# One time axis for all three phases of a macaron block, in units of 512 tokens

### Which function is being tuned?

```python
x = x + 0.5 * ffn(layernorm(x))
x = x + attn(layernorm(x))
x = x + 0.5 * ffn(layernorm(x))

def ffn(x):                       # w1 (512, 128), w2 (128, 512)
    bw = lambda w: mean(abs(w), axis=1, keepdims=True) * sign(w)
    return gelu(x @ bw(w1).T + b1) @ bw(w2).T + b2

def attn(x):                      # 16 heads of width 8
    q, k, v = (x @ w.T for w in (q_w, k_w, v_w))
    lc = sigmoid(tanh(x @ cs_w1.T + cs_b1) @ cs_w2.T + cs_b2)
    lam = clip(sigmoid(decay_params) * (1 + 0.2 * lc[..., None]), 0, 0.9995)
    state = 0                     # per head 8 x 8
    for t in range(256):
        state = state * lam[t][..., None] + k[t][..., None] * v[t][:, :, None, :]
        y[t] = einsum('bhe,bhef->bhf', q[t], state)
    return y @ o_w.T
```

### Which lines change?

The program is written anew around one loop over steps g from -18 to 77, unrolled, in every engine. Steps 0 to 63 are the 64 scans, still 1,024 columns wide. Work on 16 units of 512 tokens hangs on the same axis: four steps after one another take a unit through a phase, each phase with an offset of its own, so that at one time the first feed-forward layer works on a later unit, the projections on the next ones, and the second feed-forward layer on an earlier one. In each step VectorE does the key-value product, then the unit work, then the scan; after it, in some steps, statistics.

With it come these changes. `down` takes the GELU output as it is, in full f32, with weights that hold their scale; the splits of the GELU output are gone. The normalising is done by ScalarE alone, the mean and variance by `bn_aggr` on VectorE. GpSimd clips the decay. TensorE puts out unit results through a ring of four banks of PSUM (`take` waits until the use four before it has been read). The output projection is in two parts: `head_sums` adds up over e for the 8 components, in tiles of 32 columns side by side, and `out_proj` multiplies the 128 rows that result by the permuted weights, with the tokens as rows of its result, which does away with a transpose. The state has 12 buffers in place of 4, and q is multiplied in place.

In the diff the names `pe`, `act`, `pool` and `dve` are TensorE, ScalarE, GpSimd and VectorE; p is the phase (0, 1, 2), u the unit.

```diff
+    UNIT = BANK
+    TILES = UNIT // P
+    NU = TOKENS // UNIT
+    BLK = 2 * UNIT
+    NB = NU // 2
+    SLOTS = 4
+    NS = 12
+    F1_IN, F1_HID, F1_DOWN, F1_OUT = -16, -15, -14, -13
+    P_IN, P_QK, P_V, P_C1, P_C2 = -10, -9, -8, -7, -6
+    F2_IN, F2_HID, F2_DOWN, F2_OUT = 14, 15, 16, 17
+    FIRST, LAST = F1_IN - 2, 4 * (NU - 1) + F2_OUT
+    def unit(g, offset):
+        u, left = divmod(g - offset, 4)
+        return u if left == 0 and 0 <= u < NU else None
+    def unit_y(g):
+        n, at = divmod(g - 9, 8)
+        return 2 * n + at // 2 if at in (0, 2) and 0 <= n < NB else None
+    def unit_o(g):
+        n, at = divmod(g - 11, 8)
+        return 2 * n + at // 4 if at in (0, 4) and 0 <= n < NB else None
...
+            def take(*key):
+                use = len(slot_of)
+                slot_of[key], count_of[key] = use % SLOTS, use // SLOTS + 1
+                if use >= SLOTS:
+                    pe.wait_ge(ring_free[use % SLOTS], use // SLOTS)
+                return ring[:, use % SLOTS, :]
...
+            def down(p, u):
+                dst = take("d", p, u)
+                if u == 0 and p == 0:
+                    pe.wait_ge(prep_act, 4)
+                for j in range(NJ):
+                    await_free(pe, "h", p, u, j)
+                    ins = nc.tensor.matmul(dst, w2T[:, j * D:(j + 1) * D], gelu[:, p // 2, j, :],
+                                           start=j == 0, stop=j == NJ - 1)
+                filled(ins, "d", p, u)
+            def spread_v(g):
+                n, f = divmod(g, E)
+                if f == 0:
+                    await_free(pe, "v", 2 * n)
+                    await_free(pe, "v", 2 * n + 1)
+                if g >= 2:
+                    pe.wait_ge(scan_done, g - 1)
+                for h in (0, 1):
+                    cols = slice(h * UNIT, (h + 1) * UNIT)
+                    ins = nc.tensor.matmul(work[:, f % 2, cols], pick_v[:, f % (E // 2), :],
+                                           v_parts[:, n % 2, f // (E // 2), cols], start=True, stop=True)
+                ins.then_inc(work_filled, 1)
+            def head_sums(u):
+                dst = take("y", u)
+                n = u // 2
+                for b in (0, 1):
+                    sel = pick_y[:, 1 - b:3 - b, :].rearrange("p a h -> p (a h)")
+                    for a in range(4):
+                        f = 4 * b + a
+                        pe.wait_ge(qS_done, n * E + f + 1)
+                        ins = nc.tensor.matmul(dst[32 * a:32 * (a + 1), :], sel, state[:, (n * E + f) % NS, half(u)],
+                                               start=b == 0, stop=b == 1, tile_position=(0, 32 * a))
+                filled(ins, "y", u)
+            def out_proj(u):
+                dst = take("o", u)
+                await_free(pe, "y", u)
+                for t in range(TILES):
+                    ins = nc.tensor.matmul(dst[:, t * P:(t + 1) * P], y_sb[:, u % 2, t * P:(t + 1) * P], o_wP[:],
+                                           start=True, stop=True)
+                filled(ins, "o", u)
...
+            for g in range(FIRST, LAST + 1):
+                s = g % 4
+                if 0 <= g + 1 < NB * E:
+                    spread_v(g + 1)
+                if s == 0:
+                    if (u := unit(g, F2_DOWN)) is not None:
+                        down(2, u)
+                    if (u := unit(g, F1_IN)) is not None:
+                        turn_in(0, u)
+                        if u == 0:
+                            prep_down()
+                            prep_attn()
+                    if (u := unit(g, P_V)) is not None:
+                        project("v", u)
+                elif s == 1:
+                    u1, u2, up, uy = unit(g, F1_HID), unit(g, F2_OUT), unit(g, P_C1), unit_y(g)
+                    if u1 is not None:
+                        hidden(0, u1, 0)
+                        hidden(0, u1, 1)
+                    if u2 is not None:
+                        turn_out(2, u2)
+                    if u1 is not None:
+                        hidden(0, u1, 2)
+                    if up is not None:
+                        project("c1", up)
+                    if u1 is not None:
+                        hidden(0, u1, 3)
+                    if uy is not None:
+                        head_sums(uy)
+                elif s == 2:
+                    if (u := unit(g, F1_DOWN)) is not None:
+                        down(0, u)
+                    if (u := unit(g, P_IN)) is not None:
+                        turn_in(1, u)
+                    if (u := unit(g, F2_IN)) is not None:
+                        turn_in(2, u)
+                    if (u := unit(g, P_C2)) is not None:
+                        project("c2", u)
+                else:
+                    u2, u1, up, uy, uo = unit(g, F2_HID), unit(g, F1_OUT), unit(g, P_QK), unit_y(g), unit_o(g)
+                    if uy is not None:
+                        head_sums(uy)
+                    if uo is not None:
+                        out_proj(uo)
+                    if u2 is not None:
+                        hidden(2, u2, 0)
+                        hidden(2, u2, 1)
+                    if u1 is not None:
+                        turn_out(0, u1)
+                    if u2 is not None:
+                        hidden(2, u2, 2)
+                    if up is not None:
+                        project("q", up)
+                    if u2 is not None:
+                        hidden(2, u2, 3)
+                    if up is not None:
+                        project("k", up)
...
+            def query(g):
+                n, f = divmod(g, E)
+                pool.wait_ge(scan_done, g + 1)
+                if f == 0:
+                    await_free(pool, "q", 2 * n)
+                    await_free(pool, "q", 2 * n + 1)
+                nc.gpsimd.tensor_tensor(state[:, g % NS, :], qT[:, n % 2, :], state[:, g % NS, :], ALU.mult
+                                        ).then_inc(qS_done, 1)
...
+            def normalise(p, u):
+                act.wait_ge(shift_done[p], u + 1)
+                if u >= 1:
+                    await_full(act, "in", p, u - 1)
+                for t in range(TILES):
+                    ins = nc.scalar.activation(xn[:, p, t, :], x_res[:, u * TILES + t, :], ACT.Identity,
+                                               bias=shift[:, p, t:t + 1], scale=rstd[:, p, t:t + 1])
+                ins.then_inc(xn_done[p], 1)
+            def split_v_hi(u):
+                src = await_full(act, "v", u)
+                if u >= 4:
+                    act.wait_ge(work_filled, (u // 2 - 1) * E)
+                for a in (0, 1):
+                    nc.scalar.copy(v_parts[0:P // 2, u // 2 % 2, a, half(u)], src[a * P // 2:(a + 1) * P // 2, :]
+                                   ).then_inc(v_hi_done, 1)
...
+            def split_v_lo(u):
+                src = await_full(dve, "v", u)
+                for a in (0, 1):
+                    dve.wait_ge(v_hi_done, 2 * u + 1 + a)
+                    ins = nc.vector.tensor_tensor(v_parts[P // 2:P, u // 2 % 2, a, half(u)],
+                                                  src[a * P // 2:(a + 1) * P // 2, :],
+                                                  v_parts[0:P // 2, u // 2 % 2, a, half(u)].bitcast(F32), ALU.subtract)
+                freed(ins, "v", u)
+            def key_value(g):
+                n, f = divmod(g, E)
+                dve.wait_ge(work_filled, g + 1)
+                if f == 0:
+                    await_free(dve, "k", 2 * n)
+                    await_free(dve, "k", 2 * n + 1)
+                nc.vector.tensor_tensor(work[:, f % 2, :], work[:, f % 2, :], kT[:, n % 2, :], ALU.mult
+                                        ).then_inc(kv_done, 1)
+            def scan(g):
+                n, f = divmod(g, E)
+                if f == 0:
+                    dve.wait_ge(lam_done, 2 * n + 2)
+                if g >= NS and (g - NS) % E in (0, 4):
+                    await_full(dve, "y", 2 * ((g - NS) // E) + 1)
+                dve.wait_ge(kv_done, g + 1)
+                nc.vector.tensor_tensor_scan(state[:, g % NS, :], lam[:, n % 2, :], work[:, f % 2, :], 0.0,
+                                             ALU.mult, ALU.add).then_inc(scan_done, 1)
...
+            for g in range(FIRST, LAST + 1):
+                s = g % 4
+                if 0 <= g < NB * E:
+                    key_value(g)
+                if s == 0:
+                    if (u := unit(g, F1_IN)) is not None:
+                        split_lo(0, u)
+                    if (u := unit(g, P_V)) is not None:
+                        split_v_lo(u)
+                    if (u := unit(g, F1_OUT + 1)) is not None:
+                        moments(1, u)
+                elif s == 1:
+                    if (u := unit(g, F2_OUT)) is not None:
+                        add_result("t", 2, u)
+                elif s == 2:
+                    if (u := unit(g, F2_IN)) is not None:
```

(223 more changed lines are left out.)

693 lines of the change are left out of this document (211 added, 482 removed).

### What does the profiler show before the change?

The page is one execution under the profiler, slowest core; times in us unless marked ns, Lnnn a source line. Parts: engine busy times, 40 slices in busy tenths (PEclk is TensorE's granted clock), DMA queues, the critical chain, the costliest instruction groups (busy, mean ns, idle before and its releaser), DMA issues. The chain is left out here.

```text
span 558.3 us, 5230 instructions
## 1 busy us (share of the span) xinstructions
PE 421.4 (75%) x1455; PEld 247.0 (44%) x1455; DVE 502.5 (90%) x702; ACT 272.8 (49%) x342; POOL 330.4 (59%) x177
## 2 busy tenths in 40 slices
PE   2787887777778878878788788687957867677794
PEld 2565665554325333334343333342523345555572
DVE  6699999985799999999999999999999489999963
ACT  3867667765434333432343334323402166777782
POOL 2466666663267485585674855756747465666662
PEclk9979889999798989989989999999788888999998
DMA  8400000000000000000000000000000000111122
GB/s 220 144 2 0 0 0 1 1 0 1 1 0 0 1 1 0 0 0 0 0 0 0 0 2 0 0 1 0 0 1 1 1 0 0 39 38 38 38 76 75
DMA packets 18756, 9.50 MB, mean 17 GB/s; under 512 B 1068, under 2 KB 18608, under 8 KB 18736
## 3 DMA queue, kind: packets, MB, share of 16 engines
q1 hardware_dynamic: 16640, 8.39, 5.3%
q10 hardware_dynamic: 2096, 0.87, 0.6%
HBM read 5.07 MB, written 4.19 MB: 17 GB/s over the span
## 5 line engine op out<-in xcount | busy, mean ns | idle before, releaser
L301 POOL TENSOR_TENSOR qS<-qT,state 128x1024 f32<-128x1024 f32 x64 | 151.3, 2364 | 120.0 <-DVE state L683 100.9
L283 POOL TENSOR_TENSOR gelu_lo<-state,gelu_hi 128x1024 fp32r<-128x1024 f32 x48 | 115.8, 2414 | 65.0 <-ACT gelu_hi L424 34.8
L683 DVE TENSOR_TENSOR_SCAN state<-lam,work 128x1024 f32<-128x1024 f32 x64 | 146.1, 2282 | 3.2 <-DVE lam L659 0.7
L832 PE MATMUL acc<-qS,o_wT 128*128 128x512 f32 x256 | 132.4, 643 | 2.6 <-POOL qS L301 2.6
L415 ACT ACTIVATE state<-work,b_sb,alpha 128x1024 f32<-128x1024 f32 x64 | 77.3, 1209 | 23.8 <-PE work L757 23.5
L666 DVE TENSOR_TENSOR work<-work,kT 128x1024 f32<-128x1024 f32 x64 | 77.6, 1212 | 0.3
L832 PEld LDWEIGHTS acc<-qS,o_wT 128*128 128x128 f32 x256 | 52.0, 206 | 56.8 <-issue 47.9
L822 PE MATMUL work<-v_parts,pick_v 128*128 128x512 f32 x128 | 48.9, 465 | 33.5 <-DVE state L683 32.9
L403 ACT ACTIVATE xn<-x_res,neg_mean_rstd,rstd 128x128 f32 (+1 forms) x92 | 37.8, 483 | 69.7 <-POOL neg_mean_rstd L257 69.7
L703 PE MATMUL turn<-ident,yT 128*128 128x128 f32 x192 | 30.3, 309 | 49.8 <-DVE v_parts L602 24.9
L575 DVE TENSOR_SCALAR xn<-x_res,neg_mean,rstd 128x128 f32<-128x128 f32 (+1 forms) x100 | 56.1, 628 | 10.0 <-POOL rstd L254 10.0
(11 more groups left out here) (86 smaller groups left out, 558.6 us busy)
## 6 DMA issues: line engine op xcount, KB each, us to landing
x_res<-in_L_attn_x SPq DMA_DIRECT2D x8, 512.0 KB, 4.8
out<-x_res SPq DMA_DIRECT2D x8, 512.0 KB, 3.2
qS<-in_L_ffn_w ACTq DMA_DIRECT2D x2, 256.0 KB
state<-in_L_attn_q_w ACTq DMA_DIRECT2D x1, 64.0 KB
state<-in_L_attn_k_w ACTq DMA_DIRECT2D x1, 64.0 KB
state<-in_L_attn_v_w ACTq DMA_DIRECT2D x1, 64.0 KB
state<-in_L_attn_o_w ACTq DMA_DIRECT2D x1, 64.0 KB
cs_w_sb<-in_L_attn_cs_w ACTq DMA_DIRECT2D x1, 64.0 KB
```

The costliest lines, as they stand in the source:

```text
L283: nc.gpsimd.tensor_tensor(gelu_lo[:, j, :], gelu[:, j, :], gelu_hi[:, j, :].bitcast(F32), ALU.subtract).then_inc(pool_lo_done, 1)
L301: nc.gpsimd.tensor_tensor(qS[:, f % NP, :], qT[:, par, :], state[:, f % NP, :], ALU.mult).then_inc(qS_done, 1)
L683: nc.vector.tensor_tensor_scan(state[:, f % NP, :], lam[:, par, :], work[:, f % 2, :], 0.0, ALU.mult, ALU.add).then_inc(work_drained, 1)
L832: ins = nc.tensor.matmul(acc[:, half], o_wT[:, f, :], qS[:, f % NP, half], start=(f == 0), stop=(f == E - 1))
```

### What were the times without the change?

| what | us |
|---|---|
| time, median of 3 runs | 562.0 (558.99 to 562.35) |
| span of the profiled execution | 558.3 |
| VectorE busy | 502.5 (90%) |
| TensorE busy | 421.4 (75%) |
| GpSimd busy | 330.4 (59%) |
| ScalarE busy | 272.8 (49%) |

### What happened to the run time?

Slower: a run takes 13.8% more time than it did.

| | before | after |
|---|---|---|
| time, median | 560.9 us | 639.9 us (639.4 to 640.1) |
| ratio to before | | 1.138, 95% interval 1.133 to 1.143 |
| span of the profiled execution | 558.3 us | 637.6 us |
| from the start to the first scan | 146.5 us | 85.6 us |
| from the first scan to the end of the last | 292.9 us | 508.4 us |

The overlap of the phases does what it says: the stretches without a scan are 136.2 us shorter. The stretch with the scans is 215.5 us longer, and the difference is the 79.3 us of the two spans. VectorE, the engine that set the pace before, has 154 us less to do, and it is no longer what sets the pace.

A forecast was written before the change was run, and what follows sets the result against it. The prediction took VectorE to bound the kernel before, and afterwards a path from scan to scan through TensorE's work. It summed 524 - 67 + 25 + 75 + 40 = 597 us and predicted 595 us, range 525 to 660.

The forecast's parts named there:

- VectorE bounds the kernel before, and the change takes much of its work away: VectorE, busy 502.5 of 558.3 us, loses normalising, GELU output splits and decay clip, about 56, 68 and 9 us.
- The unit work starts only after the previous scan and holds the next one: TensorE's spread waits for the previous scan, so all it makes for VectorE's unit work follows, and the next scan waits.
- Step 0 of four takes 10.2 us and step 2 9.7 us: Scan loop: TensorE about 5.6, ScalarE copies 1.2, VectorE 1.1, scan 2.3 make 10.2 us; the other about 9.7.
- Step 1 takes 5.0 us, step 3 6.3 to 8.8 us: Scan loop, the other two of every four steps: about 5.0 us and 6.3 to 8.8 us.
- Head sums overlap only in part, 25 us: Summing over e on TensorE: its four column tiles were taken to overlap only in part, adding 25 us.
- 524 us for 64 steps: Scan loop, fully loaded: 33 us for four steps, so 524 us for all 64.
- 67 us saved where a phase has no unit: Steps in which one of the feed-forward phases has no unit were to save about 67 us.
- Lead-in 75 us, lead-out 40 us: The 18 steps ahead of the first scan take about 75 us, loads included; those behind the last about 40.
- The other side: VectorE alone sets the step, 475 us: TensorE's results come early enough: 64 x 5.6 + 115, about 475 us; faster by over 1% got 0.25.

### Why the kernel became slower, and what the prediction missed

**The main cause is the place of one wait.** In every step TensorE first spreads the values for the next step into a buffer that the previous scan must have left, and only then makes what VectorE adds and splits between its key-value product and its scan. So each scan waits for a chain that starts at the end of the scan before: in step 2 of four (steps are counted modulo 4) spread 0.73 us, down projection 3.45, ScalarE's copies 1.7, split 0.69, statistics 0.78, scan 2.2. A step in the middle of the kernel takes 9.4 us (a round of eight about 75), where the kernel before took 4.65 us (37.2 for eight) for scans with less other work around them. The run that shows it moved the spread behind the step's other products and changed nothing else: 557.2 us in place of 639.9, against 560.9 before the change. The wait's place costs 83 us, more than the whole loss of 79.

The 83 us came out in steps 1 and 3, which fell from 6.8 to 4.2 us and from 8.4 and 10.0 to 4.7 and 4.8; steps 0 and 2 kept about their length, with 9.1 to 13.3 us. And part of it is the clock: with TensorE's long waits gone, the granted clock from the first scan to the last rose from 0.84 to 0.92. So the 83 us and the 35 us of the clock below overlap and can't be added.

Point by point:

- *VectorE bounds the kernel before, and the change takes much of its work away.* Right: its busy time fell from 502.5 to 348.1 us, and the time rose all the same, since it idles 196 of the 508 us from the first scan to the end of the last.
- *The unit work starts only after the previous scan and holds the next one.* Right, and with it the direction.
- *Step 0 of four takes 10.2 us and step 2 9.7 us.* Right for the plain case: 10.33 us, and 9.5 and 10.8 us in turn. The f32 down projection in them takes 3.45 us, forecast as 3.4. Made one pass, which should have saved 2.6 us a step, it saved 1.5 to 2.2 us where ScalarE's wait for GpSimd did not hold the step, and 33 us in all.
- *Step 1 takes 5.0 us, step 3 6.3 to 8.8 us.* This failed, and it is the larger part of what was mis-sized. They took 6.8 us and 8.4 to 10.0 us. The durations came from rows at full clock, and from the end of the scan before to their own scan the granted clock was 0.50 in a step 1 (1.2 GHz) and 0.58 in a step 3, where both levels occur. Ahead of them TensorE had waited 3.8 to 4.9 us for the scan. With these waits filled by products that nobody reads, the clock was 1.00 there, the same steps took 5.1 and 6.2 to 8.3 us, and the kernel 604.6 us: the low clock costs about 35 us (only waits between steps 8 and 51 were filled). The same products start 0.43 us apart in a step 1 behind a wait of 4.89 us, and 0.23 us apart in a step 1 with the wait filled. The Trainium skill ("TensorE: Matmul & The Clock Gate", Part 1: The HAM clock gate) has a gate set the clock by how busy TensorE has been recently. The trace agrees with that.
- *A wait that was not in the sum.* ScalarE's copy of q waits for GpSimd's last product with the buffer it overwrites, which comes behind the scan of the same step, and it holds a GELU and the normalising behind it. With a third buffer for q the kernel took 619.1 us, 21 us less, and the step that this wait lengthens, one in eight, 10.3 in place of 12.3 us.
- *Head sums overlap only in part, 25 us.* The reason failed, but the term was not too large. Eight f32 products of 32 columns took 1.9 us at full clock (16 records), where full width would take 8 x 0.86 = 6.9 us, so most of the four tiles' work overlaps. Yet 16 units at 1.9 us are 30 us, and in a step 3 at the low clock one takes 3.1 to 3.4 us. The head sums hold 5.5% of the chain that ended last, about 35 us. No run took them out.
- *524 us for 64 steps, and 67 us saved where a phase has no unit.* Two errors that partly cancel. With the head sums the forecast had 549 us for fully loaded steps (33 us for four would give 528 and not 524, a slip of 4 us); at the measured 75.3 us for eight they would take 602, so 53 more. The two runs that took away the low clock and the wait for q gave 35 and 21 us, which is about that. The lighter steps at both ends saved 94 us (602 less the 508 measured) and not 67. That 27 us of the 53 were made up there is luck.
- *Lead-in 75 us, lead-out 40 us.* They took 85.6 and 43.6 us. With them and 508.4 us for the middle, forecast as 482, the difference of 597 and 637.6 us is accounted for: 11, 4 and 26 us.
- *The other side: VectorE alone sets the step, 475 us.* Not reached even with the wait moved and the third buffer: 541.0 us. By the trace with the wait moved, two things hold the steps. The ring of four banks ties TensorE to VectorE: in step 3 TensorE stands 2.68 us until VectorE has read a result four uses back. And GpSimd, whose share of the chain that ended last is 24% there, against 10% in the changed kernel, multiplies by q before it makes the scale and shift that the normalising of the next units waits for; with the third buffer too it holds 26%. That is read, not tested.

The forecast's range held the time, but its middle gave a loss of 33 us where 79 was measured: the path that it named was right, and what failed were the durations of steps 1 and 3, taken at full clock, and the missing wait for q.

### What carries over to other kernels?

In an engine's order of work, put whatever waits for the slowest partner behind the work that this partner needs next: the same instructions in another order were worth 83 us here. When a schedule makes TensorE wait for as long as here (3.8 to 4.9 us) between bursts, price the bursts at the rows of the low clock. Then look for the engine that holds the chain next, here by the trace GpSimd. And look for buffers whose last reader runs after the very step that overwrites them; a third buffer gave 21 us here.

### What did the runs show of the hardware that was not expected?

Adding 308 products that nobody reads made a kernel 35 us faster, since the granted clock of the middle stretch rose from 0.84 to 0.94. Two rows of the changed kernel's timeline, the same spread with its idle time before:

```profile
334.05 1.19 PE L267 MATMUL work<-v_parts,pick_v 128*128 128x512 f32 x2 [3.86 <-DVE state L697]
...
342.75 0.74 PE L267 MATMUL work<-v_parts,pick_v 128*128 128x512 f32 x2 [0.57 <-DVE state L697]
```

Behind 3.86 us of idling the two products took 1.19 us, behind 0.57 us 0.74 us. Elsewhere, after 3.77 us, the spread still took 0.73 us, and only the head sums right behind it ran at the low level; start us, us, what, idle before:

```profile
361.09 1.92 PE L280 MATMUL ring<-state,pick_y 128*32 128x512 f32 x16
...
372.61 0.73 PE L267 MATMUL work<-v_parts,pick_v 128*128 128x512 f32 x2 [3.77 <-DVE state L697]
...
373.27 3.43 PE L280 MATMUL ring<-state,pick_y 128*32 128x512 f32 x16
```

The head sums also show four column tiles side by side in full f32: 16 records in 1.92 us at the full level, 3.43 us at the low one. The Trainium skill ("TensorE: Matmul & The Clock Gate", Part 3: Packing small matmuls) reports a speedup of 2.38 for three column tiles. The trace is in keeping with it: with four, 6.9 / 1.92 = 3.6, where the 6.9 us are worked out from the rows at full width and not measured on this product.
